# Written-out feed-forward turns, with rank sums, places and normalisation moved within a turn

## What was changed

The loop over turns 3 to 6 is replaced by the same turns written out, with constants for addresses and for the numbers waited for. TensorE runs the rank sums of the first batch of places between its transposes and its W1 products, not after them. VectorE places that batch directly after its choice, ahead of the first batch's feed-forward step. In the turn that has products and no places (k = 2), ScalarE normalises ahead of the second relu. Three extra semaphore increments (`settle`) on VectorE are dropped.

```diff
@@ -271,13 +271,7 @@
 
             def one(k):
                 turn(pair(k), pair(k - 1), pair(k - 2) if k > 2 else [], pair(k + 1), k, (k - 1) // 2)
-            if not entered:
-                one(2)
-            with eng.Fori(0, NPAIR // 2 - 2) as four:
-                b = four * 4
-                turn(pair_of(b + 6, 2), pair_of(b + 4, 0), pair_of(b + 2, 2), pair_of(b + 8, 0), four * 2 + 3, four + 1)
-                turn(pair_of(b + 8, 0), pair_of(b + 6, 2), pair_of(b + 4, 0), pair_of(b + 10, 2), four * 2 + 4, four + 1)
-            for k in range(NPAIR - 1, NPAIR + 2):
+            for k in range(3 if entered else 2, NPAIR + 2):
                 one(k)
 
         def settle(eng):
@@ -797,11 +791,15 @@
                                .rearrange("p (t k) -> p t k", t=TPB), ACT.Copy).then_inc(s["h2_copies"], 1)
 
             def turn(products, rows, places, nxt, k, used):
-                for batch in products:
+                for i, batch in enumerate(products):
                     m_evac(*batch)
+                    if i > 0 and not places:
+                        for row in rows:
+                            normal(*row, k, used)
                     relu(*batch)
-                for batch in rows:
-                    normal(*batch, k, used)
+                if places or not products:
+                    for batch in rows:
+                        normal(*batch, k, used)
                 for batch in nxt:
                     stage(*batch)
                 for batch in rows:
@@ -1106,10 +1104,10 @@
                 for i in range(2):
                     if products:
                         m_transposes(*products[i])
-                        hidden(*products[i])
                     if places and i == 0:
                         ranks(*places[0])
                     if products:
+                        hidden(*products[i])
                         mlp_out(*products[i])
                 if places:
                     ranks(*places[1])
@@ -1517,7 +1515,6 @@
                 step.wait()
                 step(dve.tensor_tensor(tok(X, b, 0, TPB), tok(X, b, 0, TPB), zt[:, :, :], ALU.add))
                 step.wait()
-                settle(dve)
                 for t in range(TPB):
                     step(dve.bn_stats(stats[:, j * TPB + t, :], tok1(X, b, t)))
                 step.wait()
@@ -1609,10 +1604,9 @@
                 for i in range(2):
                     if places and i == 0:
                         pick(*places[0])
+                        place(*places[0])
                     if rows:
                         mlp_out(*rows[i], i)
-                    if places and i == 0:
-                        place(*places[0])
                 if rows:
                     group_stats(k, 0, 2 * TPB)
                 if places:
```

## The computation

```python
y = y @ Wo + x
z = _rms_norm(y, ln2_w)
z = jax.nn.relu(z @ W1) @ W2
return z + y
...
router_logits = x @ gate_w.T
scores = jax.nn.sigmoid(router_logits.astype(jnp.float32))
_, topk_ids = jax.lax.top_k(scores + e_bias[None, :], K)
topk_w = jnp.take_along_axis(scores, topk_ids, axis=1)
topk_w = topk_w / jnp.sum(topk_w, axis=1, keepdims=True)
...
x = x + ga * _L0_attn_ref(h, ...)
h = _layernorm(x, axis=-1) * (1 + cb) + sb
x = x + gb * _L0_ffn_ref(h, ...)
```

## The kernel as it stood

| what | us |
|---|---|
| median of 3 runs | 685.56 |
| profiled execution: its own time, and its span in the profile | 686.9, 685.0 |
| VectorE busy in the span | 458.8 |
| TensorE busy in the span | 474.9 |
| GpSimd busy in the span | 390.4 |
| of that, the 128 scatters of rows | 125.0 |
| GpSimd idle before scatters, put down to the row numbers (11 times) | 26.9 |
| turn from 350 to 373 us: busy VectorE, TensorE, GpSimd, ScalarE | 16.16, 14.67, 15.38, 7.84 |
| turn from 373 to 395 us: the same | 16.03, 14.78, 15.59, 7.84 |

### One profiled run, no edit

How to read it: one execution, slowest core, us unless ns; L and a number is a source line. 1 busy time by engine, 2 the same in 40 slices (tenths; PEclk the granted TensorE clock), 3 DMA queues, 4 the chain that set the end, 5 groups by cost and what they waited for, 6 DMA issues and landing times.

```text
span 685.0 us, 16172 instructions
## 1 busy us (share of the span) xinstructions
PE 474.9 (69%) x4426; PEld 367.0 (54%) x4427; DVE 458.8 (67%) x1522; ACT 315.6 (46%) x683; POOL 390.4 (57%) x606
## 2 busy tenths in 40 slices
PE   2458888888888776776766674221999999981057
PEld 0235555555555554655554553211899889981036
DVE  5776888888888767767668768850466666662028
ACT  0336777777777774343333332300666556440000
POOL 5564666666665400444676767773277777777700
PEclk8567999999999999999778876555999999995569
DMA  7995000000006006010111111145454545421179
GB/s 201 319 263 147 2 0 0 0 1 0 0 1 247 2 1 185 31 40 27 53 58 48 56 53 56 53 130 151 111 144 129 147 128 145 127 86 54 50 299 326
DMA packets 68855, 66.30 MB, mean 97 GB/s; under 512 B 8912, under 2 KB 60336, under 8 KB 68800
## 3 DMA queue, kind: packets, MB, share of 16 engines
q1 hardware_dynamic: 52096, 43.64, 21.5%
q0 software_dynamic: 8192, 17.84, 7.4%
q10 hardware_dynamic: 8512, 4.20, 2.1%
HBM read 40.86 MB, written 27.93 MB: 100 GB/s over the span
## 4 chain that ended last, share of the span: by engine, by line
DVE 31%; issue 24%; PE 20%; DVEq 6%; POOL 6%; ACT 6%; SPq 3%; DMA 3%; POOLq 1%; ACTq 0%
DVE L L1322 6%; PE PS L1056 4%; POOL ys L656 4%; DVE yidx L1732 3%; PE PS L950 2%; PE PS L1068 2%; PE PS L1239 2%; SPq L426 2%; DVEq L336 2%; POOL QKR L536 2%; ACT YT L711 2%; DVE YQ L1730 1%; PE PS L1170 1%; PE PS L1079 1%; DVEq L1730 1%
## 5 line engine op out<-in xcount | busy, mean ns | idle before, releaser
L638 POOL DMA_INDIRECT xs<-YQ,posi x128 | 125.0, 976 | 107.0 <-issue 79.8
L656 POOL DMA_INDIRECT ys<-YQ,yidx x128 | 122.7, 959 | 60.4 <-issue 34.5
L1322 DVE TENSOR_TENSOR L<-PS,BIAS 128x768 f32<-128x768 f32 x128 | 116.5, 952 | 39.8 <-PE PS L953 34.1
L704 ACT ACTIVATE PR<-L 128x768 f32<-128x768 f32 x128 | 105.9, 842 | 60.9 <-DVE L L1322 58.8
L1730 DVE SCALAR_TENSOR_TENSOR YQ<-PS,tag,YQ 128x128 f32 x160 | 56.1, 351 | 46.1 <-DVE yidx L1732 30.8
L950 PE MATMUL PS<-YQ 32*128 32x256 f32 x512 | 47.5, 441 | 28.9 <-DVE L L1322 27.1
L1170 PE MATMUL PS<-BIAS,V 128*128 x320 | 63.2, 342 | 4.2 <-issue 2.1
L1170 PEld LDWEIGHTS PS<-BIAS,V 128*128 128x128 f32 x320 | 52.1, 193 | 11.4 <-issue 11.4
L1056 PE MATMUL PS<-RAW,w1s 128*128 128x256 f32 x128 | 40.4, 470 | 13.8 <-ACT RAW L769 13.8
L950 PEld LDWEIGHTS PS<-YQ 32*128 32x128 f32 x512 | 21.1, 190 | 48.5 <-DVE L L1322 33.4
L836 ACT ACTIVATE L<-PS 128x384 f32<-128x384 f32 x40 | 19.7, 491 | 54.4 <-PE PS L1170 52.0
(11 more groups left out here) (256 smaller groups left out, 1117.9 us busy)
## 6 DMA issues: line engine op xcount, KB each, us to landing
PR<-xs SPq DMA_DIRECT2D x160, 72.0 KB
BIAS<-ys SPq DMA_DIRECT2D x12, 512.0 KB, 8.5
modb<-mod_rows SPq DMA_DIRECT2D x1, 4096.0 KB, 14.2
dist_rep<-dist_row SPq DMA_DIRECT2D x4, 768.0 KB, 7.5
xs<-pad_row SPq DMA_DIRECT2D x33, 72.0 KB, 12.1
xs<-pad_row SPq DMA_DIRECT2D x1, 2304.0 KB, 18.1
X<-in_x ACTq DMA_DIRECT2D x4, 512.0 KB, 6.3
BIAS<-dist_rep SPq DMA_DIRECT2D x4, 512.0 KB, 8.4
```

Source lines behind the costliest of these rows:

```text
L638: pool.indirect_dma_start(out=xs, out_offset=bass.IndirectOffsetOnAxis(ap=posi[j][:, t * TOPK + k:t * TOPK + k + 1], axis=0), in_=ROWS[j][ ...
L656: pool.indirect_dma_start(out=ys, out_offset=bass.IndirectOffsetOnAxis(ap=yidx[:, n:n + 1], axis=0), in_=YQ[:, n * D:(n + 1) * D], in_offs ...
L704: act.activation(PR[u % 4][:, :], L[u % 2][:, :], ACT.Exp).then_inc(s["exp_done"], 1)
L1322: return dve.tensor_tensor(L[u % 2][:, :].rearrange("p (j w) -> p j w", j=2), PS[:, at:at + 2, 0:HW], BIAS[:, u, :].rearrange("p (j w) -> ...
```

## Timing with the edit

The kernel now needs 1.6% less time.

The changed kernel takes 675.46 us (median of 4 runs, 674.75 to 676.98) where the kernel before takes 685.68 us (4 runs): 10.2 us less, a ratio of 0.9838 with a 95% interval of 0.982 to 0.9857. Its profiled execution took 676.17 us, with a span of 674.5 us.

The account below looks back on a forecast made before the run. The last scatter and the pad writes after VectorE were to bound the stage's end. GpSimd could give 10.5 plus about 4 us, VectorE 9.4 + 3 plus small savings; 11 of 14 us were taken: 674.5 us, range 670 to 680.

Parts of the forecast that it names:

- The main cause: Feed-forward and routing stage: ranks fit TensorE's idle time before the W1 products, so place starts about 4.5 us earlier.
- Two deadlines at the stage's end: End of feed-forward and routing needs the last scatter and SyncE's 32 pad writes after VectorE; both end at about 470 us.
- Rank waits and small savings: VectorE's turns: 9.4 us of rank waits in four turns go; dropped semaphore increments save tenths of a microsecond per turn.
- An earlier place, and GpSimd's earlier start: Place follows the choice directly, about 4.5 us earlier; GpSimd's earlier start counts about 4 us towards the stage's end.
- Scatters nearly back to back: GpSimd's 112 scatters need 141.6 us, some 143 with loop ends, of 153.5 us: 10.5 us to give back.
- The loop's jump: VectorE's turn at 350 us: written-out turns remove a stall of about 3 us and some register work.
- ScalarE's order near zero: Turn without places: ScalarE's change gives near zero, since TensorE's own order holds the logits anyway.
- The way to the other side,: Late choices make ranks delay W1 products 1 to 2 us in five turns, plus code loading: 690 us; slower 0.05.
- The last step,: Whole stage: of the 14 us on GpSimd's side, 11 us taken, since a turn cannot be shorter than its scatters' 20.4 us.

## Review

### Why the prediction was right in its time, and which steps were not

The forecast was 674.5 us, in a range of 670 to 680; measured were 675.46 us.

**The main cause.** TensorE ran the rank sums of a pair's first batch after the W1 products, so VectorE stood at its place step and everything behind it came late. Ranks ahead of the W1 products, together with turns written out instead of looped, take that away. With the new order of ranks and places alone the kernel took 680.79 us, with written-out turns alone 682.91 us, with these two together 675.01 us, against 685.97 us before. VectorE's last row numbers come at 436.75 us instead of 449.12, and the expert stage's first load starts at 459.64 instead of 471.73 us.

**Two deadlines at the stage's end.** The prediction said that the last scatter and the pad writes, which follow VectorE's end, both hold the end and have to move together. That was right: they moved by 11.6 and 12.3 us. In the kernel before the pad writes were the later of the two: the first load starts 1.69 us after the last of them is issued and 3.09 us after the last scatter's start. Where the pads were done long before (TensorE's gap filled with useless work), the load followed the last scatter's start by 2.56 us, so before, the scatters had about 0.5 us to spare. In the changed kernel it is 1.91 us from the pads and 2.63 us from the last scatter: now the scatters hold the end, by about 0.2 us.

**Rank waits and small savings.** The prediction took 9.4 us of waiting for ranks, in four turns, and 3 us for the loop's jump off VectorE's time. VectorE's end did move by their sum, 12.4 us, but the terms came out otherwise, so that part of the sum is luck. With the new order and written-out turns alone, the stretch from 296 us to VectorE's last row numbers shrank from 153.3 to 141.2 us. The waits that VectorE's wait view lists there gave 8.2 of these 12.1 us (20.9 to 12.7; those for ranks only 5.6, from 9.4 to 3.8), the short gaps between its instructions 2.6 (19.1 to 16.5), its busy time the rest. The prediction called the dropped increments worth tenths of a microsecond per turn, and so they are: the idle time at their places fell by 5.2 us over the kernel. But they do not reach the end. In the whole change the short gaps are down to 11.9 us and the waits up again to 17.5 (4.7 for ranks, 7.7 for ScalarE's normalised rows), and VectorE has its last row numbers at 436.75 us instead of 436.99. With written-out turns alone the wait for ranks rose to 14.0 us: without the new order, most of that saving is waited away.

**An earlier place, and GpSimd's earlier start.** This step failed: "about 4 us for its earlier start" was counted towards the end. GpSimd's first scatter of the turns did come 4.4 us earlier (311.66 against 316.10 us), but it then waited 3.18 us for batch 3. With the place step put back behind the feed-forward step, and all else as changed, that first scatter came 1.0 us later (312.67 us), yet the last one came at 456.85 us instead of 457.01, and the kernel took 675.37 us, the same. The unbroken run of scatters begins with batch 3's row numbers, and these came 2.8 us earlier (scatter at 324.66 against 327.43 us).

**Scatters nearly back to back.** The prediction expected GpSimd's waits within the turns to give back up to 10.5 us. Counted as the prediction did, from the first scatter of the turns to the last, they gave back 7.2 (152.5 to 145.4 us from start to start), as part of what the earlier start won went into the wait before batch 3. From batch 3 on, the run shortened by 8.9 us, from 141.2 to 132.35. The mechanism was right, the size too large. That GpSimd would then be the floor was shown by filling TensorE's gap: VectorE's pad writes were done 6.2 us before the first load, and the time stayed at 675.4 us. That a scatter costs GpSimd's own time agrees with the Trainium skill, "DMA: Bandwidth & Descriptors", section "SWDGE vs HWDGE vs iDMA", which says that for DMAs issued from GpSimd a processor core there computes the descriptors in software; here each scatter of 128 rows kept GpSimd busy for 0.96 us and came every 1.264 us.

**The loop's jump.** "About 3 us" held only under the new order: with it in the loop, the step across the jump took 9.1 us where it takes 6.0 elsewhere. In the kernel before, the jump made that step 0.8 us longer (11.92 against 11.07 to 11.14), because that turn had no wait for ranks; with written-out turns alone a wait of 2.78 us took the stall's place. So the two terms had to be taken away together, as the change does.

**ScalarE's order near zero.** With it and the increments as before, the kernel took 675.01 us, so the two together give nothing; one apart from the other was not tried.

**The way to the other side,** ranks that hold up the W1 products, did not come: in the turns of the trace, W1 waits for ScalarE's copy (0.58 us in the first, 1.15 to 1.21 us in the others) and not for the choice. With the new order and the loop kept it did come, once: at the jump TensorE waited 3.82 us for the choice, and W1 followed the ranks at once. What the prediction missed is the gap that the moved ranks leave behind them, told below.

**The last step,** 11 of 14 us, came out as 10.2 us, while the stage itself ended 12.1 us earlier in the profile. The other 1.6 us of the profile's 10.5 us went after 459.64 us; it isn't the same in all executions (spans of the changed kernel ran from 673.0 to 675.2 us), and it was not followed further.

### What to carry to other kernels

When an engine waits at one step, look for whose order puts that step late, and move the small producer into that engine's idle time; saving instructions on the waiting engine alone mostly lengthens its waits (ranks from 9.4 to 14.0 us here with written-out turns alone). Before counting an earlier start as a gain, follow the buffer or number that the run after it needs: here the second batch's, not the first's. And before speeding up a ring of engines that wait for each other (TensorE, ScalarE and VectorE here), see how full the engine beside it is: 104 scatters at 1.264 us left about 2 us to win.

### What the runs showed of the hardware that was not expected

Small rank sums between the W1 and the W2 products had a use nobody had given them. With them there, TensorE's idle gap before the W2 products of a pair's first batch was 0.5 to 0.6 us, and these took 2.05 to 2.20 us in all five turns. With them moved away the gap was 1.11 us, and the same products took 3.57 to 3.78 us in three of the five turns, with a granted clock of 0.50 to 0.55 of full speed in those stretches, the lower level (1.2 GHz), and 2.05 us at 1.00, the upper one (2.4 GHz), in the other two. The mean granted clock of whole turns did not tell this: it was 0.76 of full speed in the stretches from 316 to 359 us before as well as after. Three useless transposes in the gap (0.49 to 0.85 us) brought the W2 products back to 2.05 to 2.56 us, at 0.79 to 1.00. Over all profiles, 12 of the 20 such stretches took 3.50 us or more in the four kernels that left the gap open, and none of 15 in the three that had rank sums or transposes in it. The Trainium skill, "TensorE: Matmul & The Clock Gate", section "Part 1: The HAM clock gate", says that a clock gate in front of TensorE sets its rate by how busy it has been recently; these runs agree, as the fill alone raised it. The slower products cost nothing that shows in the times, as the scatters were the floor.

A semaphore increment of its own between two VectorE instructions is not free either. At the three places where the change drops one, VectorE's idle time before the next instruction was 6.9 us with the 48 increments (new order and written-out turns alone) and 1.7 us without them in the whole change, about 0.11 us less for each.
